# Soft mixture of experts behind attention: W1 applied ahead of the gather

## The chip, the core and the metric

The kernel runs on one core of one Trainium2 chip. The core has a matrix engine (PE in the profile, its weight loads in a line of their own, PEld), a vector engine (DVE), a scalar engine (ACT), GpSimd (POOL), and SyncE (SP), which here only issues DMAs. Each engine works through its own list of instructions in order; semaphores order the engines against each other. The metric is the time of one execution on the device, in microseconds, as the median over runs.

## The reference, cut to what matters

Input is x with 2 sequences of 1024 rows of 256 numbers. First comes causal attention with 16 heads (4 key and value heads of width 128, rotary positions), a residual and a layer norm; then a soft mixture of 16 experts with 128 slots each, a residual and a layer norm. The change is in the second half:

```
x_ln    = layernorm(x) * gamma + beta                       # 1024 x 256 for each sequence
x_n     = l2norm(x_ln) * scale;  mu_n = l2norm(mu, 0)
logits  = einsum('bnd,des->bnes', x_n, mu_n)                # 16 experts x 128 slots
dispatch = softmax(logits, over the rows n)
combine  = softmax(logits, over all e, s)
slot_in  = einsum('bnd,bnes->besd', x_ln, dispatch)         # the gather: 256 numbers a slot
h        = gelu(einsum('besd,edh->besh', slot_in, W1) + b1) # 64 numbers a slot
slot_out = einsum('besh,ehd->besd', h, W2) + b2
out      = einsum('bsd,bns->bnd', slot_out, combine)        # the spread
```

All of it is in float32. The matrix engine has two ways for that here: plain float32 operands, for which the compiler issues two products with a weight load each, and operands of type float32r, which are split by hand into a high and a low part and multiplied in three products (high by high, high by low, low by high).

## The kernel before

The kernel has two stages, one after the other. `attend` (lines 215 to 970) takes the first 841 us. At its end it also prepares the rows of sequence 0 for the experts: it normalises them, scales each to length one times `scale`, turns them and stores both parts in `xT` (`row_unit`, `turn_unit`, `unit_hi`, `unit_lo`).

`experts` (lines 1170 to 1848) goes through 32 steps s, one for each expert of sequence 0 and then of sequence 1. Four steps make a unit u; j is the step's place in its unit. Each engine's list comes from one plan, `plan_experts` (lines 973 to 1151): the order of the `put` calls is the order in which every engine meets its own instructions.

What a step does, by its names in the plan:

- `logits` (PE, 12 products of 128x512): the 1024 logits of each slot, into `ring`, which has room for one step. `top` (DVE) takes the largest, `exp` (ACT) the exponentials for the dispatch, `keep` (ACT) a copy for the combine. The next `logits` wait for `keep`, so there is a loop from step to step.
- `turn` (PE, 8 transposes): the exponentials with rows on the partitions, in two halves. `turned_hi` (ACT) and `turned_lo` (DVE) split them into `dispatch`.
- `gather` (PE), after every second step for a pair of experts: 48 products of 128x256 of the split rows `row_parts` with the split `dispatch`. `gathered` (DVE) multiplies by 1/sum, which `wide_inverse` (PE) and `inverse_taken` (DVE) have spread over the partitions.
- Once a unit: `hidden` (PE), the product of the four gathered experts with W1, `gelu` (ACT), `output` (PE), the product with W2, and `slot_hi`, `slot_lo` (DVE). `peaks`, `wide` (PE), `shift` (POOL), `weight`, `weight_hi` (ACT), `weight_lo_a` and `weight_lo_b` (POOL, DVE) make the combine weights; `spread` (PE, 12 products of 128x258 a row tile) and `combine` (DVE) apply them, one unit later.

`split_rows` splits the rows of a sequence at its start: `rows_hi` on ACT, `rows_lo` on DVE. The plan does it in step 0 and again after the last `gather` of sequence 0, between the first `logits` of sequence 1 and their `top`. W1 of a unit is loaded by SyncE, the first at the start of `experts`. The psum tile `small` has two banks, which `gather`, `hidden` and `output` take in turn; `free_small` waits for who empties the bank.

Of the kernel before, what the change touches and what calls it, by code (L numbers as in the profile page):

```python
# [22 lines left out]
def plan_attention(sequences, heads, groups):  # L23
# [118 lines left out]
    for step, (H, w, p) in enumerate(flow):  # L142
# [72 lines left out]
def attend(shared, gamma_d, beta_d, row_scale_d, nc, y_sb, slot_vectors, mu_loaded, mu_d, x_d, wq_d, wk_d, wv_d, wo_d, head_scale_d, cos_d, sin_d, ident_d, hidden_d):  # L215
# [51 lines left out]
    with ExitStack() as ctx:  # L267
# [13 lines left out]
        norms, inv_mu, ffn_scale = (shared[name] for name in ("norms", "inv_mu", "scale"))  # L281
# [105 lines left out]
        def _(sp):  # L387
            sp.dma_start(ident[:, :], ident_d).then_inc(ident_loaded, 16)
            sp.dma_start(y_sb[:, 0:TILES, :], x_rows[0]).then_inc(x_loaded[0], 16)
            for kind, *which in plan:  # L390
# [31 lines left out]
                if kind == "turn_exps" and tuple(which) == (2, 0, 0):  # L422
# [3 lines left out]
                    sp.dma_start(ffn_scale[:, :], row_scale_d.rearrange("(a d) -> a d", a=1).broadcast_to([P, 1])).then_inc(row_consts_loaded, 16)  # L426

# [154 lines left out]
        def _(act):  # L582
# [3 lines left out]
            for kind, *which in plan:  # L586
# [110 lines left out]
                if kind == "corner":  # L697
# [5 lines left out]
                    nc.scalar.activation(corner[:, slot % 2, :], turned[:, n % 2, PAIR:3 * P], ACT.Copy).then_inc(done[kind], 1)  # L703
                if kind == "diag_hi":
                    tile = tuple(which)
                    n, slot = flow_at[tile], slot_at[tile]
                    act.wait_ge(done["turn_exps"], n + 1)
# [17 lines left out]
        def _(dve):  # L725
# [18 lines left out]
            for kind, *which in plan:  # L744
# [4 lines left out]
                if kind == "mu_inv":  # L749
                    dve.wait_ge(done["mu_norms"], 1)  # L750
                    step(nc.vector.tensor_scalar(norms[:, :], norms[:, :], L2_EPS, None, ALU.max))
                    settle()
                    nc.vector.reciprocal(inv_mu[:, :], norms[:, :]).then_inc(done[kind], 1)
# [28 lines left out]
                if kind == "row_scale":  # L782

                    dve.wait_ge(done["row_length"], 1)
                    dve.wait_ge(row_consts_loaded, 3 * 16)
                    step(nc.vector.tensor_scalar(row_std[:, :], row_std[:, :], L2_EPS, None, ALU.max))
                    settle()
                    step(nc.vector.reciprocal(row_factor[:, :], row_std[:, :]))
                    settle()
                    nc.vector.tensor_scalar(row_factor[:, :], row_factor[:, :], ffn_scale[:, 0:1], None, ALU.mult).then_inc(done[kind], 1)  # L790
# [51 lines left out]
                if kind == "diag_lo":  # L842
                    tile = tuple(which)
                    n, slot = flow_at[tile], slot_at[tile]
                    dve.wait_ge(done["corner"], slot + 1)
# [127 lines left out]
def plan_experts(sequences, experts, tiles):  # L973
# [46 lines left out]
    def split_rows(b):  # L1020
        put(("rows_hi", b, 0), ("rows_hi", b, 1))
# [31 lines left out]
    for s in range(total + 3):  # L1053
# [6 lines left out]
        if changed:  # L1060
            put(("hidden", v))
            spread(v - 1, (4, 5))
# [869 lines left out]
```

## Time and profile before

| what | value |
|---|---|
| median of 3 runs | 1248.53 us (1247.53 to 1248.81) |
| the profiled execution's own time | 1247.83 us |
| its span, first to last instruction | 1245.5 us |
| PE busy | 1172.1 us (94%), 8096 products |
| DVE busy | 815.2 us (65%) |
| ACT busy | 789.5 us (63%) |
| POOL busy | 697.2 us (56%) |
| mean granted clock of PE | 0.985 |

The span is what the profile's lines add up to; about 2.3 us of the execution lie around it. A busy share is an average over both stages. The lines of one engine are in order, so a chain of waits can be followed back from the last instruction: it tells which engine held the time at each moment.

### The profile page before, as it was taken

Reading aid. Unit: us, or ns where it says so; the run is one execution under the profiler, and the core shown is the slowest. Engines: PE = TensorE matmul, PEld = TensorE weight load, DVE = VectorE, ACT = ScalarE, POOL = GpSimd, SP = SyncE. Lnnn points to the kernel's source line nnn. Section 1 sums busy time; section 2 is a strip of 40 time slices with the busy share of each in tenths; the row PEclk is TensorE's granted clock in tenths of the full one; section 3 lists DMA queues with packets and bytes.
Section 4 is the critical chain, followed back from the end, with each engine's and each line's share of the span. In section 5 each row is a group of like instructions: output and inputs, shape, how many; then the busy total and the mean of one; then the engine's idle time right before and its main releaser. Section 6 shows DMA issues by size and latency. Waiting matters only on the chain. (4 is left out here: it accounts for less than half of the span.)

```text
span 1245.5 us, 23595 instructions
## 1 busy us (share of the span) xinstructions
PE 1172.1 (94%) x8096; PEld 1080.2 (87%) x8096; DVE 815.2 (65%) x1900; ACT 789.5 (63%) x1634; POOL 697.2 (56%) x473
## 2 busy tenths in 40 slices
PE   4999999999999999999899999987899999989996
PEld 3798998899989998999899899986799988888986
DVE  5565675666676677567656666775666666776666
ACT  2666666666676677777676667654678757556552
POOL 2766767657756674777855675401457534436430
PEclk9999999999999999999999999998899999999999
DMA  3231211121111211121111211101001101001101
GB/s 97 81 107 44 56 31 43 31 57 43 31 27 47 56 27 31 43 56 31 44 30 46 54 27 27 27 1 31 26 14 32 30 9 31 15 26 47 31 10 34
DMA packets 48772, 47.57 MB, mean 38 GB/s; under 512 B 13064, under 2 KB 43272, under 8 KB 48400
## 3 DMA queue, kind: packets, MB, share of 16 engines
q1 hardware_dynamic: 48368, 45.99, 14.3%
q8 instruction: 67, 1.10, 0.4%
q14 instruction: 49, 0.40, 0.1%
q10 hardware_dynamic: 288, 0.07, 0.0%
HBM read 24.03 MB, written 2.10 MB: 21 GB/s over the span
## 5 line engine op out<-in xcount | busy, mean ns | idle before, releaser
L529 PE MATMUL ring<-kT,qT 128*128 128x384 f32 (+5 forms) x1152 | 245.9, 349 | 9.7 <-ACT exps L694 3.8
L694 ACT ACTIVATE exps<-ring,neg_max 128x128 f32<-128x128 f32 (+7 forms) x256 | 189.4, 743 | 59.5 <-DVE neg_max L834 58.8
L834 DVE CUSTOM_DVE_ANT_0 ring<-ring,hidden 128x128 f32<-128x128 f32 (+7 forms) x256 | 191.5, 768 | 33.3 <-PE ring L529 32.6
L529 PEld LDWEIGHTS ring<-kT,qT 128*128 128x128 f32 x1152 | 186.7, 190 | 22.6 <-issue 4.9
L715 ACT ACTIVATE exp_parts<-turned 128x512 fp32r<-128x512 f32 x192 | 114.5, 597 | 132.3 <-PE turned L544 111.3
L565 PE MATMUL mix<-exp_parts,v_parts 128*128 128x256 f32 x1152 | 183.9, 295 | 0.4 <-DVE exp_parts L853 0.4
L544 PE MATMUL turned<-ident,exps 128*128 128x128 f32 x1152 | 178.5, 273 | 5.4 <-DVE diag_parts L847 3.0
L544 PEld LDWEIGHTS turned<-ident,exps 128*128 128x128 f32 x1152 | 141.2, 141 | 24.0 <-issue 4.3
L853 DVE TENSOR_TENSOR exp_parts<-turned,exp_parts 128x512 fp32r<-128x512 f32 x192 | 131.8, 686 | 32.7 <-ACT exp_parts L715 32.4
L565 PEld LDWEIGHTS mix<-exp_parts,v_parts 128*128 128x128 f32 x1152 | 148.8, 189 | 0.6 <-DVE exp_parts L853 0.6
L959 POOL TENSOR_TENSOR cos_part<-taken,cos_sb 128x1024 f32<-128x1024 f32 x38 | 91.3, 2402 | 98.6 <-ACT taken L662 98.6
L847 DVE TENSOR_TENSOR diag_parts<-turned,diag_parts 128x256 fp32r<-128x256 f32 x128 | 54.0, 422 | 123.8 <-ACT diag_parts L708 123.5
L962 POOL TENSOR_TENSOR rotated<-rotated,sin_sb 128x1024 f32<-128x1024 f32 x38 | 91.2, 2400 | 76.7 <-DMA rotated<-taken 76.7
L1392 PE MATMUL ffn_ring<-xT,ffn_mu 128*128 128x512 f32 x384 | 105.4, 427 | 2.9 <-POOL ffn_mu L1857 2.5
L577 PE MATMUL ring<-wo_sb,mixed 128*128 128x256 f32 x768 | 106.1, 287 | 1.5 <-DVE mixed L840 1.2
L868 DVE SCALAR_TENSOR_TENSOR y_sb<-ring,inv_sum,y_sb 128x256 f32<-128x256 f32 x256 | 105.7, 475 | 0.4 <-PE ring L577 0.3
L577 PEld LDWEIGHTS ring<-wo_sb,mixed 128*128 128x128 f32 x768 | 96.3, 190 | 2.5 <-DVE mixed L840 1.8
L1424 PE MATMUL ffn_small<-ffn_dispatch,ffn_row_parts 128*128 128x256 f32 x768 | 98.0, 284 | 0.2
L1392 PEld LDWEIGHTS ffn_ring<-xT,ffn_mu 128*128 128x128 f32 x384 | 75.7, 204 | 21.4 <-POOL ffn_mu L1857 2.7
L966 POOL TENSOR_TENSOR cos_part<-cos_part,rotated 128x1024 f32<-128x1024 f32 x38 | 91.1, 2397 | 5.4
L1424 PEld LDWEIGHTS ffn_small<-ffn_dispatch,ffn_row_parts 128*128 128x128 f32 x768 | 93.5, 188 | 0.7 <-DVE ffn_dispatch L1718 0.7
L840 DVE TENSOR_TENSOR mixed<-mix,mixed 128x256 fp32r<-128x256 f32 x128 | 53.4, 418 | 57.5 <-ACT mixed L722 56.8
(208 smaller groups left out, 2266.2 us busy)
## 6 DMA issues: line engine op xcount, KB each, us to landing
rotated<-taken SPq DMA_DIRECT2D x76, 256.0 KB, 3.7
raw_q<-in_L_attn_Wq_dram SPq DMA_DIRECT2D x32, 128.0 KB, 3.6
raw_o<-in_L_attn_Wo_dram SPq DMA_DIRECT2D x32, 128.0 KB, 3.3
ffn_mu_next<-in_L_ffn_mu_dram SPq DMA_DIRECT2D x28, 128.0 KB, 2.4
y_sb<-in_L_attn_x_dram SPq DMA_DIRECT2D x2, 1024.0 KB, 6.9
exps_and_mu<-in_L_ffn_mu_dram SPq DMA_DIRECT2D x1, 2048.0 KB, 9.8
ffn_w_sb<-in_L_ffn_W_dram SPq DMA_DIRECT2D x16, 128.0 KB, 2.5
ffn_w_sb<-in_L_ffn_W_dram SPq DMA_DIRECT2D x8, 256.0 KB
```

Of the source, the lines that this page charges most:

```text
L529: last = nc.tensor.matmul(ring_cols(item, half * BANK, piece), qT[:, H % QUERIES, a, i * P:(i + 1) * P], kT[:, G % 2, m, half * piece:(hal ...
L544: last = nc.tensor.transpose(bank[:, k * P:(k + 1) * P], exp_row(w, i)[:, j * P:(j + 1) * P], ident[:, :])
L565: last = nc.tensor.matmul(mix[:, window % 2, 0:PAIR], v_parts[:, G % 2, a, j * P:(j + 1) * P], parts[:, m, half * PAIR:(half + 1) * PAIR], ...
L577: last = nc.tensor.matmul(ring_cols(item, t * D, D), mixed[:, window % 2, a, t * P:(t + 1) * P], wo_sb[:, H % 2, m, :], start=k == 0, stop ...
L694: nc.scalar.activation(dst, tile, ACT.Exp, bias=neg_max[:, H % 2, i:i + 1], scale=-1.0, accum_out=row_sum[:, H % 2, i:i + 1]).then_inc(don ...
L715: nc.scalar.activation(exp_parts[:, slot % HELD, 0, :], turned[:, n % 2, :], ACT.Copy).then_inc(done[kind], 1)
L834: nc.vector.tensor_tensor_reduce(tile, tile, later, -1.0, 3.0e38, ALU.add, ALU.min, neg_max[:, H % 2, i:i + 1]).then_inc(done[kind], 1)
L853: nc.vector.tensor_tensor(exp_parts[:, slot % HELD, 1, :], turned[:, n % 2, :], exp_parts[:, slot % HELD, 0, :].bitcast(F32), ALU.subtract ...
L868: last = nc.vector.scalar_tensor_tensor(y_row, ring_cols(("output", H, w), t * D, D), inv_sum[:, H % 2, i:i + 1], y_row, ALU.mult, ALU.add)
L959: nc.gpsimd.tensor_tensor(part, taken[:, :], cos_sb[:, :], ALU.mult).then_inc(done[kind], 1)
L1392: last = nc.tensor.matmul(ring[:, half * BANK:(half + 1) * BANK], mu[:, g % 3, a, c, :], rowsT[:, m, c, half * BANK:(half + 1) * BANK], st ...
L1424: last = nc.tensor.matmul(small_at_item(("gather", pair, 0))[:, c * 2 * S:(c + 1) * 2 * S], row_parts[:, a, t, c * P:(c + 1) * P], dispatc ...
```

## The change

The product with W1 is taken ahead of the gather. For each unit the rows are multiplied by the four W1 of the unit (`fold`: in four parts of two row tiles each, 12 products of 128x256 a part), from the unit-length rows in `xT` and a split W1; `folded_a` (ACT) and `folded_b` (DVE) multiply by the row's length and store. The gather then works on 64 columns an expert: 16 plain float32 products a pair, the first expert's result on partitions 0 to 63, the second's on 64 to 127, in turn. `hidden` goes; `gelu` reads what `gathered` has scaled. `dispatch` is no longer split: `turned_a` (ACT) copies one half, `turned_b` (DVE) the other. `row_parts` and `split_rows` go. The folds of a unit stand one in a step, from j = 1 of the unit before, except at the start of a sequence, where all four stand behind the first `logits`. The first W1 is loaded in the attention, into `units`. The scalar `scale` moves to `inv_mu`, with its sign kept at the rows. In the attention, `corner` and `diag_hi` share one signal.

```diff
-            plan.extend([("corner", H, w, p), ("diag_hi", H, w, p), ("diag_lo", H, w, p)])
+            plan.extend([("diag_hi", H, w, p), ("diag_lo", H, w, p)])
...
+                if kind == "turn_exps" and tuple(which) == (28, 0, 0):
+                    sp.wait_ge(done["turn_unit"], TILES // 2)
+                    for c in range(KT):
+                        sp.dma_start(units[:, c, :].rearrange("p (e h) -> p e h", e=4),
+                                     w1_d[0:4, c * P:(c + 1) * P, :].rearrange("e p h -> p e h")).then_inc(shared["w1_first_loaded"], 16)
...
+                    step(nc.vector.tensor_scalar(sign[:, :], ffn_scale[:, :], 0.0, 2.0, ALU.is_ge, ALU.mult))
+                    settle()
+                    step(nc.vector.reciprocal(inv_mu[:, :], norms[:, :]))
+                    step(nc.vector.tensor_scalar(sign[:, :], sign[:, :], -1.0, None, ALU.add))
+                    settle()
+                    step(nc.vector.tensor_tensor(ffn_scale[:, :], ffn_scale[:, :], sign[:, :], ALU.mult))
+                    settle()
+                    nc.vector.tensor_scalar(inv_mu[:, :], inv_mu[:, :], ffn_scale[:, 0:1], None, ALU.mult).then_inc(done[kind], 1)
...
-    def split_rows(b):
-        put(("rows_hi", b, 0), ("rows_hi", b, 1))
+    def split_w1(u):
+        if u < units:
+            put(("w1_hi", u), ("w1_lo", u))
+
+    def fold(u, i):
+        if u < units and u % 4:
+            put(("fold", u, i), (taker(i), u, i))
+
+    def begin(g):
+
+        u = g // 4
+        put(("logits", g), *[("fold", u, i) for i in range(4)])
+        put(("top", g), (taker(0), u, 0), ("exp", g), (taker(1), u, 1), ("keep", g), (taker(2), u, 2))
+        put(("run", g), ("inverse", g), (taker(3), u, 3))
+
+    def taker(i):
+
+        return "folded_b" if i in (0, 3) else "folded_a"
...
-                put(("turn", s, half), ("turned_hi", s, half), ("turned_lo", s, half))
+                put(("turn", s, half), ("turned_b" if half else "turned_a", s, half))
...
-            put(("gather", s // 2, 0))
+            put(("gather", s // 2))
+        if j == 1 and live:
+            put(("gathered", s // 2))
+            fold(u + 1, 0)
...
+        if j == 3 and live:
+            put(("gathered", s // 2))
+            fold(u + 1, 2)
+        if j == 2 and live:
+            fold(u + 1, 1)
+        if j == 0 and live:
+            fold(u, 3)
...
         if change:
-            put(("logits", s + 1))
-            split_rows(1)
-            put(("rows_lo", 1, 0), ("rows_lo", 1, 1))
-            put(*[(kind, s + 1) for kind in ("top", "exp", "keep", "run", "inverse")])
+            put(("gelu", u))
+            begin(s + 1)
...
+        if j == 0:
+            split_w1(u + 1)
...
+                if kind == "fold":
+
+                    u, i = which
+                    pe.wait_ge(done["w1_lo"], u + 1)
+                    if u == PER:
+                        pe.wait_ge(done["unit_lo"], TILES // 2)
+                    free_small(item)
+                    for half in range(2):
+                        t = 2 * i + half
+                        for n, (c, a, m) in enumerate(passes):
+                            last = nc.tensor.matmul(small_at_item(item)[:, half * UNIT * H:(half + 1) * UNIT * H],
+                                                    rowsT[:, a, c, t * P:(t + 1) * P], w1_parts[:, m, c, :],
+                                                    start=n == 0, stop=n == len(passes) - 1)
+                    last.then_inc(done[kind], 1)
...
                     for t in range(TILES):
...
+                        for k in range(2):
+                            at_k = 2 * (pair % 2) + k
+                            last = nc.tensor.matmul(small_at_item(item)[k * H:(k + 1) * H, 0:S], folded[:, u % 2, t, at_k * H:(at_k + 1) * H],
+                                                    dispatch[:, t, k, :], start=t == 0, stop=t == TILES - 1)
                     last.then_inc(done[kind], 1)
...
+                    for half in range(2):
+                        t = 2 * i + half
+                        last = nc.scalar.activation(folded[:, u % 2, t, :], small_at_item(("fold", u, i))[:, half * UNIT * H:(half + 1) * UNIT * H],
+                                                    ACT.Copy, scale=lengths[:, u // PER, t:t + 1])
+                    last.then_inc(done[kind], 1)
...
-                    act.wait_ge(done["hidden"], v + 1)
+                    act.wait_ge(done["gathered"], 2 * v + 2)
...
+                    for k in range(2):
+                        rows_k = slice(k * H, (k + 1) * H)
+                        last = nc.vector.tensor_tensor(gathered[:, 2 * (pair % 2) + k, :], small_at_item(("gather", pair))[rows_k, 0:S],
+                                                       inverse_wide[rows_k, k, :], ALU.mult)
...
+                if kind == "w1_lo":
+                    (u,) = which
+                    pool.wait_ge(done["w1_hi"], u + 1)
+                    nc.gpsimd.tensor_tensor(w1_parts[:, 1, :, :], w1_of(u),
+                                            w1_parts[:, 0, :, :].bitcast(F32), ALU.subtract).then_inc(done[kind], 1)
```

## Rows read from the trace of the kernel before

**Rows 1.** The page's first part: busy us, share of the span, instructions
```profile
PE 1172.1 (94%) x8096; PEld 1080.2 (87%) x8096; DVE 815.2 (65%) x1900; ACT 789.5 (63%) x1634; POOL 697.2 (56%) x473
```

**Rows 2.** Chain of waits, steps 28 and 29: start us, us, what
```profile
1168.87 0.87 PE ffn_turned L1402 x8
1169.74 1.94 PE ffn_small L1436 x16
1171.68 3.00 PE ffn_ring L1392 x12
1174.68 5.75 PE ffn_spread L1486 x48
...
1182.15 0.88 PE ffn_turned L1402 x8
1183.03 2.80 PE ffn_ring L1392 x12
...
1186.04 5.76 PE ffn_small L1424 x48
```

**Rows 3.** Groups by line and shape: busy us, mean ns, idle before
```profile
L1424 PE MATMUL ffn_small<-ffn_dispatch,ffn_row_parts 128*128 128x256 f32 x768 | 98.0, 284 | 0.2
...
L1718 DVE TENSOR_TENSOR ffn_dispatch<-ffn_turned,ffn_dispatch 128x512 fp32r<-128x512 f32 x64 | 41.2, 685 | 16.4 <-ACT ffn_dispatch L1513 16.3
L1880 POOL TENSOR_TENSOR ffn_kept<-ffn_kept,ffn_peak_wide 128x1024 f32<-128x1024 f32 x16 | 40.5, 2561 | 39.3 <-DVE ffn_peak_wide L1801 20.4 <-ACT ffn_peak_wide L1606 18.8
...
L1436 PE MATMUL ffn_small<-ffn_gathered,ffn_w_sb 128*64 128x128 f32 x128 | 15.7, 276 | 0.8 <-DVE ffn_gathered L1741 0.8
...
L1761 DVE TENSOR_TENSOR ffn_row_parts<-rows,ffn_row_parts 128x1024 fp32r<-128x1024 f32 x4 | 8.3, 2113 | 0.4 <-ACT ffn_row_parts L1507 0.4
...
L1801 DVE COPY ffn_peak_wide<-ffn_turned 128x512 f32<-128x512 f32 x8 | 5.5, 692 | 14.9 <-PE ffn_turned L1464 14.9
```

**Rows 4.** Weight loads in the same view: 128 columns, then 64 columns
```profile
L1424 PEld LDWEIGHTS ffn_small<-ffn_dispatch,ffn_row_parts 128*128 128x128 f32 x768 | 93.5, 188 | 0.7 <-DVE ffn_dispatch L1718 0.7
...
L1436 PEld LDWEIGHTS ffn_small<-ffn_gathered,ffn_w_sb 128*64 128x64 f32 x128 | 13.8, 137 | 2.7 <-DVE ffn_gathered L1741 2.3 <-issue 0.4
```

**Rows 5.** Evictions of 128x256 and 128x512 on ACT, same view
```profile
L708 ACT ACTIVATE diag_parts<-turned 128x256 fp32r<-128x256 f32 x128 | 49.6, 388 | 0.0
...
L1513 ACT ACTIVATE ffn_dispatch<-ffn_turned 128x512 fp32r<-128x512 f32 x64 | 34.8, 592 | 30.6 <-PE ffn_turned L1402 30.5
```

**Rows 6.** Chain of waits, step 2: logits, largest, exponentials, copy kept
```profile
870.03 2.82 PE ffn_ring L1392 x12
872.88 1.24 DVE ffn_neg_max L1700
874.38 1.31 ACT ffn_exps L1573 x2
875.71 1.12 ACT ffn_kept L1584
```

**Rows 7.** Windows: stretch, us, busy of PE, PEld, DVE, ACT, POOL, PEclk, DMA
```profile
849.20:889.60 40.40, 34.01 (x196) 29.56 (x197) 28.23 (x60) 21.86 (x33) 6.43 (x5) 0.88 0.03 7
889.60:931.30 41.70, 40.21 (x271) 36.14 (x269) 25.62 (x43) 29.95 (x47) 23.10 (x14) 0.96 0.10 27
931.30:975.60 44.30, 44.11 (x319) 40.71 (x318) 27.68 (x47) 34.38 (x63) 28.95 (x18) 1.00 0.09 25
...
1011.40:1031.70 20.30, 17.08 (x126) 15.28 (x126) 12.35 (x14) 5.31 (x8) 12.10 (x5) 1.00 0.08 20
1031.70:1074.50 42.80, 41.34 (x277) 37.35 (x278) 31.16 (x58) 28.16 (x41) 13.26 (x8) 0.96 0.07 20
...
1201.10:1236.00 34.90, 32.70 (x212) 29.52 (x210) 22.52 (x48) 10.99 (x15) 6.74 (x2) 1.00 0.00 1
```

**Rows 8.** Timeline of SyncE's queue around head 28: start us, us, issue
```profile
737.25 1.08 SPq L421 DMA_DIRECT2D raw_o<-in_L_attn_Wo_dram  x1
758.96 0.47 SPq L416 DMA_DIRECT2D rotated<-taken  x1
```

More of the change, by code:

```diff
@@ L696, in _ @@
                                          ).then_inc(done[kind], 1)
-                if kind == "corner":
+                if kind == "diag_hi":
                     tile = tuple(which)
@@ L702, in _ @@
                         act.wait_ge(done["weigh"], flow_at[diagonals[slot - 2]] + 1)
[L703 to L707, printed above, removed]
+                    nc.scalar.activation(corner[:, slot % 2, :], turned[:, n % 2, PAIR:3 * P], ACT.Copy)
                     nc.scalar.activation(diag_parts[:, slot % 2, 0, :], turned[:, n % 2, 0:PAIR], ACT.Copy).then_inc(done[kind], 1)
@@ L1047, in early @@
             put(("inv_3", 0))
-    put(("mu_hi", 0), ("mu_lo", 0), ("mu_hi", 1), ("mu_lo", 1))
-    put(("logits", 0), ("top", 0), ("exp", 0), ("keep", 0), ("run", 0), ("inverse", 0))
+    split_mu(0)
+    split_w1(0)
+    split_mu(1)
+    begin(0)
     split_mu(2)
@@ L1077, in plan_experts @@
         if ripe and j == 0:
-            if not changed:
-                put(("hidden", v))
             if last_unit:
                 put(("weight", v, 1), ("weight", v, 0))
-            put(("gelu", v))
+            if not changed:
+                put(("gelu", v))
         if ahead and not change:
@@ L1192, in count @@
         return at[(kind, *which)] + 1
-    SMALL = ("gather", "hidden", "output")
+    SMALL = ("gather", "fold", "output")
     TURNED = ("turn", "turn_unit", "peaks", "wide", "wide_inverse")
-    small_fills = [item for item in plan if item[0] in SMALL and (item[0] != "gather" or item[2] == 0)]
+    small_fills = [item for item in plan if item[0] in SMALL]
     small_at = {item: n for n, item in enumerate(small_fills)}
@@ L1321, in _ @@
                     sp.dma_start(mu_next[:, g % 2], mu_d.rearrange("(c p) e s -> p c e s", p=P)[:, :, g % E, :]).then_inc(done[kind], 16)
-                if kind == "hidden" and which[0] + 1 < UNITS:
-                    sp.wait_ge(done["hidden"], which[0] + 1)
+                if kind == "w1_lo" and 0 < which[0] < UNITS - 1:
+                    sp.wait_ge(done["w1_lo"], which[0] + 1)
                     load_w1(which[0] + 1)
@@ L1346, in free_small @@
                         pe.wait_ge(done["gathered"], count("gathered", which[0]))
-                    if kind == "hidden":
-                        pe.wait_ge(done["gelu"], count("gelu", *which))
+                    if kind == "fold":
+                        taken_by = "folded_b" if which[1] in (0, 3) else "folded_a"
+                        pe.wait_ge(done[taken_by], count(taken_by, *which))
                     if kind == "output":
@@ L1428, in _ @@
-                if kind == "hidden":
-                    (v,) = which
-                    pe.wait_ge(done["gathered"], 2 * v + 2)
-                    pe.wait_ge(w1_loaded, (v + 1) * KT * 16)
-                    free_small(item)
-                    for k in range(UNIT):
-                        for c in range(KT):
-                            last = nc.tensor.matmul(small_at_item(item)[0:H, k * S:(k + 1) * S], w1_sb[:, c, k, :],
-                                                    gathered[:, c, k, :], start=c == 0, stop=c == KT - 1)
+                if kind == "fold":
+                    u, i = which
[10 more added lines that the diff above has]
+                    last.then_inc(done[kind], 1)
```

135 lines of the change are left out of this document (69 added, 66 removed).

## The prediction

> **What bounds the kernel now.** I read the page's first part, then the chain of waits, then the groups by line and shape, then windows of the expert stage. PE is busy 94% of the span, DVE 65% [rows 1]. The average hides where PE is not the bound, so the chain counts: in a settled unit it runs through PE alone, each piece starting where the last one ended [rows 2]. The step with j = 0 takes 13.28 us (1168.87 to 1182.15), the one with j = 1 takes 9.65 us (1182.15 to 1186.04 + 5.76). In the window of the settled unit 2 PE is idle 0.2 of 44.3 us; in units 0, 1 and 4, and where the sequence changes, it is idle 6.4, 1.5, 1.5 and 3.2 us, with a granted clock of 0.88 to 0.96 in the first three [rows 7]. So in the experts a microsecond off PE is a microsecond off the time, down to the loop from step to step. That loop is logits 2.82, largest 1.24 and a small scaling before the next start at 874.38, exponentials 1.31, kept copy 1.12 [rows 6]: 2.9 us from the end of the logits to the end of the exponentials, 4.0 to the end of the copy.
>
> **The change, part by part.**
>
> *The old products.* A pair's gather is 48 products in 5.76 us, 120 ns each [rows 2]. `hidden` is 16 in 1.94 us, and the logits behind it take 3.00 instead of 2.80 [rows 2]: leaving the 64-column form costs 0.20. Per unit, 2 x 5.76 + 1.94 + 0.20 = 13.66 us go.
>
> *The folds.* They have the gather's shape (128x128 weights, 256 columns moving, float32r), so 12 x 120 ns = 1.44 us a part, 5.76 a unit.
>
> *The narrow gather* has no row of its own. It is 16 written products a pair, 32 on PE (float32 goes as two, as `hidden`'s 128 for 64 written show [rows 3]), each of `hidden`'s shape: 64 weight columns, 128 columns moving. From above: 1.94 us for 16 is 121 ns each with the drain at the end, 109 without (the 0.20 taken off), so 32 x 109 = 3.5 us if each product waits for the one before. From below: what holds 109 ns is the moving data, not the loads. A load of 64 columns is 51 ns shorter than one of 128 (137 against 188 [rows 4]), so 64 columns take PE some 51 to 55 ns. `hidden` can't use that, as all its products go through the same columns; the new products change between the two halves of the columns. If both halves stream at once the loads are the bound: 32 x 55 = 1.8 us. The nearest row by shape is `hidden`'s, by the resource that is left over it is the loads'. I take 1.8, as the order of the products leaves the other half free at every second one, and keep 3.5 as the other end. The Trainium skill ("TensorE: Matmul & The Clock Gate", Part 3: Packing small matmuls) says that products on different column groups run at the same time and gives 2.38 times for three of them; no row here shows it, and by it the gather would take about the 1.8 us taken above.
>
> *One settled unit.* j = 0: -1.94 - 0.20 + 1.44 = -0.7. j = 1: PE has 0.87 turn + 2.80 logits + 0.21 + 1.8 + 1.44 = 7.1, but the loop comes in: logits end at 3.7, the inverse row and its copy 0.6, largest and scaling 1.5, exponentials 1.3, in all 7.2 to 7.4; so 7.4, -2.3. j = 2: +1.44, and 0.2 because the kept copy is now later than the turn: +1.65. j = 3: -5.76 + 1.8 + 1.44 + 0.1 = -2.4, with the peaks covering the loop. Sum -3.7 a unit. With 3.5 us a gather: -0.7, -0.7, +1.5, -0.8 = -0.7.
>
> *Units 1, 2, 4, 5, 6*: 5 x -3.7 = -18.5. In units 1 and 4 folds fill waits for the exponentials and `hidden` leaves a step which the loop holds: of the 3.0 us idle and 3.4 lost to the clock (0.04 of 84.5) [rows 7] I take 3.7. Sum -22.2.
>
> *Unit 0.* Two gathers, 2 x -3.96 = -7.9; three folds of unit 1, one of them hidden in the step without a gather, +2.9; of 6.4 idle and 4.8 lost to the clock [rows 7] I take 3.7. Sum -8.7. In front of it stand unit 0's own four folds, 5.76 us, of which the 2.9 us wait for the first exponentials hides half: +2.9.
>
> *Unit 3, first three steps*: -0.7 for j = 0, and -0.6 for the rest, where ACT is full with the next sequence's rows. *Change of sequence*, 20.3 us: PE's 17.1 [rows 7] loses 3.96 and 1.94 and gains 5.76, and the wait for the split rows goes (the 128x1024 low part at 2.11 us each [rows 3], in front of the first `top`): 17.0 with 0.5 idle, -2.8. `gelu` moves in front of that first exponential; DVE's `top` covers it. *Unit 7, first three steps*: no folds, -0.7 - 2.3 + 0.2 = -2.8. *The tail*, 34.9 us [rows 7]: gather -3.96, `hidden` -1.94, but ACT's `gelu` with its table loads is then late by 2.4: -3.5.
>
> *Form changes.* 16 gathers leave the narrow form where 8 `hidden` did (their 0.20 is counted above). 16 x 0.20 = 3.2; in the eight steps that the loop holds it is mostly hidden: +2.
>
> *DVE, ACT, POOL* lie beside PE. DVE loses 64 low parts of 685 ns for 32 copies of 692 [rows 3] and gains 32 pairs of 128x256 evictions, about 0.4 us each like ACT's 388 ns [rows 5]; half of the pairs are ACT's, which loses 32 of 592 [rows 5]. Where that cover fails, see the third rival. `w1_lo` on POOL is half as wide as a 2.56 us shift [rows 3], so 1.3 us once a unit, behind `mu_lo` and ahead of `weight_lo_a`; its fold comes one step later. If it is late, PE stands at most 1.3 us, 7 times. New waits in the lists: on DVE `folded_b` waits for its fold ahead of `run` and `inverse`, needed only a step later; on ACT `folded_a` waits ahead of `mu_hi` and the next `turned_a`, but behind `exp` and `keep`, which end later than the fold; `w1_hi` waits for a fold that stands before the spread of the same step. On PE a fold waits for one of two banks of `small`, whose last taker in each case is in the step before.
>
> *Moved W1 load.* Two DMAs on SyncE at head 28, after the queue's 737.25 and before its next issue at 758.96 [rows 8]: 20 us free, and the `turn_unit` waited for was over. At the start of the experts there are as many W1 loads as before. Taken as nothing; behind it a late swap would cost the length of two issues, some 2 us. `w1_hi` and `w1_lo` of unit 0 run during the first logits. Later loads on SyncE wait for `w1_lo`, with `mu_load` queued behind them, which has two steps to spare.
>
> *Attention.* The shared signal spares a wait which `diag_hi` outlasts: nothing. Four small DVE operations at head 12 are each shorter than a 0.39 us eviction [rows 5]: at most 1.6 us, taken as nothing, as PE's queued products cover them.
>
> **Sum:** 2.9 - 8.7 - 22.2 - 1.3 - 2.8 - 2.8 - 3.5 + 2.0 = -36.4. Against the execution's own 1247.83 us (span 1245.5 and 2.3 around it): 1211.4. The median of the runs is 0.7 higher: 1212.
>
> **Rivals.**
>
> *The halves take turns* (3.5 us a gather). For it: all products of `hidden`'s shape run one behind the other, and nothing in the trace runs two at once. Five units at -0.7 with 4.0 of waits -7.5, unit 0 -5.3, opening +2.9, unit 3 -1.1, change -1.1, unit 7 -2.6, tail -3.3, form changes +2: about -16, so 1232.
>
> *DVE's order holds the steps.* The halves stream at once, but steps with j = 1 stay near 8.5 us, as four slot operations stand before `turned_b` and `top` on DVE, and those with j = 3 near 10: some 1.1 + 0.7 us, seven units, and a few us in the unit with the late layer norm: -22, so 1226. Against it: DVE is busy only 27.7 of 44.3 us in unit 2 [rows 7], before it loses the low parts.
>
> *Each change of half drains PE*: slower. There are 256 changes (16 a gather). At `hidden`'s 0.20 us for leaving its form, 51 us on the -16: +35, so 1283; it decides from 16/256 = 0.063 us a change on. Against it: 0.20 is the price of another form, and both halves have the same one. The Trainium skill ("TensorEngine Tiling (Array Packing)", Key Properties) says that changing the mode drains the engine, and changing the tile does not; on the mode the 0.20 agrees, on the tile no row speaks.
>
> **How the numbers follow.** At once: 0.60, own range 1204 to 1219. In turns: 0.22, 1226 to 1238. DVE's order: 0.11, 1219 to 1230. Drain: 0.05. No change, because the waits only move: 0.02. The range 1204 to 1233 takes in the third case whole and just over half of the second; what it leaves out (0.10 of the second, 0.07 of the last two, a few hundredths below) is 2 in 10. 0.2% (2.5 us) is about what a measurement of this kernel can tell from no change. Faster 0.93, same 0.02, slower 0.05.
>
> **What would show it.** In the chain, a gather of 32 in 1.8 to 2.0 us right, 3.5 wrong; folds of 12 in 1.44; steps with j = 1 near 7.4, j = 2 near 11.1, j = 3 near 9.3, j = 0 near 12.6; no wait of a fold for `w1_lo`; logits behind a gather's turn at 2.80. Wrong altogether if PE shows idle time inside the gathers.

## The result, and the profile after

The changed kernel takes 1244.20 us (median of 10 runs, 1242.57 to 1245.49), the kernel before 1248.91 beside it: 0.9961 of the time, 95% interval 0.9951 to 0.9971. It is faster, by 4.7 us and not by 36. The predicted 1212 and the range up to 1233 are missed. The profiled execution took 1244.05 us, its span is 1241.9; before, the span was 1245.5, so the two traces differ by 3.5.

The page's first part, after, against [rows 1]: busy us, share of the span, instructions.

```profile
PE 1149.9 (93%) x8096; PEld 1055.3 (85%) x8096; DVE 821.8 (66%) x1902; ACT 785.9 (63%) x1638; POOL 709.7 (57%) x481
```

PE has 22 us less to do, and most of that came back as idle time. Lines of the kernel after: L1437 `turn`, L1427 `logits`, L1460 `fold`, L1476 `gather`, L1526 `spread`, L1486 `output`, L1944 `shift`, L1916 `mu_lo`. The chain of waits in step 28, which answers to [rows 2], and a gather from the same view:

```profile
1063.12 1.90 PE ffn_small L1476 x32
...
1165.32 1.06 PE ffn_turned L1437 x8
1166.39 2.75 PE ffn_ring L1427 x12
1169.14 1.43 PE ffn_small L1460 x12
1170.58 5.76 PE ffn_spread L1526 x48
1176.34 1.73 PE ffn_small L1486 x8
```

A gather of 32 products takes 1.90 us where 48 took 5.76 and where I had taken 1.8; a fold 1.43. This step lasts 12.58 us (forecast 12.6). So the price of the products was right. The windows show where it went wrong: from one unit's first `turn` to the next one's (units 1, 2, 4, 5, 6, and the tail from the last step's `turn`), us, busy of PE, PEld, DVE, ACT, POOL, PEclk, DMA, against [rows 7] and, for units 5 and 6 of the kernel before, the second block:

```profile
890.08:932.62 42.54, 37.82 (x271) 32.75 (x269) 28.90 (x44) 29.12 (x46) 25.78 (x15) 0.92 0.10 26
932.62:976.75 44.13, 41.48 (x316) 36.90 (x317) 29.12 (x48) 34.60 (x62) 31.88 (x19) 1.00 0.10 25
...
1030.29:1067.31 37.02, 36.14 (x283) 32.47 (x281) 27.94 (x54) 22.05 (x31) 13.02 (x9) 1.00 0.12 30
1067.31:1118.26 50.95, 43.77 (x319) 39.70 (x317) 40.08 (x68) 30.05 (x45) 23.40 (x13) 0.93 0.10 21
1118.26:1165.32 47.06, 42.33 (x316) 38.22 (x317) 33.67 (x54) 27.01 (x42) 22.35 (x13) 0.96 0.13 40
1195.69:1232.00 36.31, 30.70 (x180) 27.15 (x178) 22.77 (x47) 10.65 (x14) 6.69 (x2) 0.86 0.00 1
```
```profile
1074.50:1122.50 48.00, 44.62 (x318) 40.77 (x317) 34.64 (x67) 29.72 (x43) 20.11 (x12) 1.00 0.09 23
1122.50:1168.70 46.20, 44.32 (x318) 40.96 (x317) 31.39 (x55) 27.06 (x40) 20.87 (x12) 1.00 0.16 47
```

Unit 4, which has little GpSimd work (13.0 us), went from 42.8 to 37.0 us. Units 1 and 2 kept their length within 1 us, with PE now idle 4.7 and 2.7 us; units 5 and 6 and the tail are longer than before. Three places show what PE waits for.

*Step 5.* Chain of waits, then GpSimd's timeline:

```profile
892.04 8.00 POOL ffn_kept L1944 x3
900.04 1.68 POOL ffn_mu L1916
...
901.76 5.49 PE ffn_ring L1427 x12
```
```profile
889.67 10.36 POOL L1944 TENSOR_TENSOR ffn_kept<-ffn_kept,ffn_peak_wide 128x1024 f32<-128x1024 f32 x4 [8.10 <-DVE ffn_peak_wide L1860]
900.00 2.40 POOL L1916 TENSOR_TENSOR ffn_mu<-ffn_mu_next,ffn_mu 128x256 fp32r<-128x256 f32 x2
```

The logits need `mu_lo`, which stands in GpSimd's list behind four shifts. PE comes sooner than before, GpSimd does not; the logits wait 3.4 us, and then take 5.49 us instead of 2.8, as the granted clock fell to half in the idle time (from 900.7 to 907.5). The same place before, on GpSimd's timeline and in the chain of waits:

```profile
897.95 0.72 POOL L1857 TENSOR_TENSOR ffn_mu<-ffn_mu_next,ffn_mu 128x256 fp32r<-128x256 f32 x1
```
```profile
899.71 4.58 PE ffn_ring L1392 x12
```

There `mu_lo` ended 1.04 us before its logits began, the smallest margin of any step but the first (these logits, too, ran at half clock in part, from 899.9 to 903.3). Now it ends 2.7 us later, counted from the unit's first `turn` (11.6 against 8.9 us). One of these microseconds is of another kind: this `mu_lo` takes 1.71 us instead of 0.72, beside DVE's `run`, which ends at 901.12.

*Head 12, in the attention.* DVE's timeline, then GpSimd's: start, length.

```profile
359.87 0.25 DVE L757 RECIPROCAL inv_mu<-norms 128x16 f32<-128x16 f32 x1
360.04 0.10 DVE L758 TENSOR_SCALAR sign<-sign 128x1 f32<-128x1 f32 x1
360.18 2.08 DVE L760 TENSOR_TENSOR scale<-scale,sign 128x1 f32<-128x1 f32 x1
362.29 0.55 DVE L762 TENSOR_SCALAR inv_mu<-inv_mu,scale 128x16 f32<-128x16 f32 x1
362.75 0.68 DVE L862 TENSOR_TENSOR exp_parts<-turned,exp_parts 128x512 fp32r<-128x512 f32 x1
```
```profile
359.89 2.35 POOL L975 TENSOR_TENSOR cos_part<-cos_part,rotated 128x1024 f32<-128x1024 f32 x1
```

The product of two single columns (L760) takes 2.08 us, to the end of GpSimd's operation (362.24). Behind it waits `exps_lo` (L862), and PE's products behind that: the transposes of the attention run 0.2 us behind those of before just ahead of this place, 4.2 just behind it, and 3.3 to 4.2 from there to the end. The granted clock is half from 364.8 to 368.2. The timeline of the kernel before has an operation of this kind at the same head, one that both kernels have, beside a GpSimd operation that ends at 359.63:

```profile
357.52 2.15 DVE L751 TENSOR_SCALAR norms<-norms 128x16 f32<-128x16 f32 x1
```

*The tail.* Chain of waits:

```profile
1202.52 3.39 POOL exps_and_mu L1944
...
1208.30 1.29 ACT ffn_hidden_h L1647 x4
...
1209.63 3.78 PE ffn_small L1486 x8
1213.41 5.02 PE ffn_spread L1526 x24
```

`gelu` (L1647) stands in ACT's list behind two weights that wait for GpSimd's shifts. The `hidden` products that once filled this time are gone; PE idles 5.1 us and then runs at half clock (0.50 during the output products).

### The profile page after: what moved, and what is told of

It is laid out like the page before. It is cut to its first block and busy times, and to the rows that moved or that the text cites. A ratio compares the mean times of both kernels' runs of the same rounds, so it can differ in the third digit from the quotient of the medians.

```text
span 1241.9 us, 23545 instructions
## 1 busy us (share of the span) xinstructions
PE 1149.9 (93%) x8096; PEld 1055.3 (85%) x8096; DVE 821.8 (66%) x1902; ACT 785.9 (63%) x1638; POOL 709.7 (57%) x481
## 5 line engine op out<-in xcount | busy, mean ns | idle before, releaser
L862 DVE TENSOR_TENSOR exp_parts<-turned,exp_parts 128x512 fp32r<-128x512 f32 x192 | 131.9, 687 | 33.5 <-ACT exp_parts L717 33.3
L1427 PE MATMUL ffn_ring<-xT,ffn_mu 128*128 128x512 f32 x384 | 103.0, 420 | 6.7 <-POOL ffn_mu L1916 5.9
L1526 PE MATMUL ffn_spread<-ffn_slots,ffn_weights 128*128 128x258 f32 x672 | 90.8, 295 | 6.6 <-DVE ffn_mixed L1867 3.2
L1427 PEld LDWEIGHTS ffn_ring<-xT,ffn_mu 128*128 128x128 f32 x384 | 74.6, 201 | 24.3 <-POOL ffn_mu L1916 6.4
L1526 PEld LDWEIGHTS ffn_spread<-ffn_slots,ffn_weights 128*128 128x128 f32 x672 | 87.6, 201 | 8.4 <-DVE ffn_weights L1838 3.6
```

What stands on the lines that cost most here:

```text
L862: nc.vector.tensor_tensor(exp_parts[:, slot % HELD, 1, :], turned[:, n % 2, :], exp_parts[:, slot % HELD, 0, :].bitcast(F32), ALU.subtract ...
L1427: last = nc.tensor.matmul(ring[:, half * BANK:(half + 1) * BANK], mu[:, g % 3, a, c, :], rowsT[:, m, c, half * BANK:(half + 1) * BANK], st ...
L1526: last = nc.tensor.matmul(spread_ps[:, t % 2, 0:WIDE], weights[:, a, k, t * P:(t + 1) * P], slots[:, m, k, :], start=k == 0 and n == 0, st ...
```

## The experiments

**Theory A:** PE's gain is lost to GpSimd, in two ways: work queued in its list behind the shifts is late for a quicker PE (the first way), and DVE operations whose operands lie in SBUF stand still while a GpSimd operation runs (the second). **Rival B:** DVE's own list holds the steps. **Rival C:** the clock falls by itself. Theory D came with the traces: ACT's list holds the steps with j = 3. Each kernel was timed beside the kernel before, whose median was 1248.7 to 1250.9; a ratio is to that. The time up to the first `turn`, with the same work in the changed kernel and in runs 2 to 7, differs by 3 us from one execution to another (854.7 to 857.8), so steps are compared by their lengths, from `turn` to `turn`.

**1. Sign and scale later** (1241.21 us, 0.9927, 0.9911 to 0.9943)
```
 if kind == "row_vary":
     ...
+    sign, sign - 1, scale * sign, inv_mu * scale   # the four operations, moved from "mu_inv"
```


> Edit: the four added small DVE operations of head 12 (sign, sign minus one, the product of scale and sign, the product with inv_mu) move to the place of row_vary, 1 head after the last head of the sequence, where DVE next waits for a root from ACT. Nothing else. Theory A (a DVE operation with its operands in SBUF stands still while a GpSimd operation runs, and the added ones stand ahead of exps_lo): the transposes of head 12 fall back by about 0.3 us instead of 4.1, the half clock behind them goes, and the kernel is 3 to 4 us faster than the changed one: about 1240.7, 0.9934 of the kernel before. Rival (the loss at head 12 comes from the merged corner and diag_hi on ACT, or from the clock by itself): the 4.1 us stay, 1244. If the operations only carry their stall to the new place, also 1244, with the loss there.


The transposes stay between 0.57 behind those of before (head 12) and 0.46 (head 13): the fall of 4 us is gone, and 3.0 us of the time. The clock is full from 360 to 370 (0.83 in the changed kernel). As A says; the trace shows it more surely than the time does (see run 13).

**2. `mu_lo` ahead of the shifts** (1235.88 us, 0.9890, 0.9877 to 0.9903)
```
     if j == 3 and live:
         put(("wide", u, 0), ("widened_a", u), ("wide", u, 1), ("widened_b", u))
+        split_mu(s + 3)          # mu_hi, mu_lo; elsewhere as before
         put(*[("shift", u, k) for k in range(4)] ...)
```


> Edit: in steps with j = 3, mu_hi and mu_lo of step s + 3 stand ahead of the four shifts of the unit instead of behind them (on ACT behind widened_a instead of behind folded_a). Nothing else. Theory A (GpSimd's list: mu_lo, queued behind 10.4 us of shifts, is late for the logits now that PE comes sooner): the 3.4 us wait of logits(6) for mu_lo goes, with the half clock behind it (5.49 instead of 2.8 us for these logits); step 5 falls from 13.7 to about 8 and the kernel by 3 to 7 us against the changed one: about 1239.5, 0.9925 of the kernel before; the shifts end 1.2 us later, which may give 1 us back where the exponentials of the weights wait. Rival B (DVE's own list sets these steps, the wait for mu_lo only shows last): another wait takes its place within 1 us, 1243 to 1244.


8.3 us, more than expected. Step 5 falls from 13.71 to 8.87, and step 24 from 17.44 to 14.39, which I had not foreseen. No operation is saved; an order in GpSimd's list, which is busy 57% of the span, was worth 8 us (`mu_hi` moved with it on ACT, but in step 5 the chain above runs through GpSimd).

**3. Short shifts** (1227.96 us, 0.9817, 0.9804 to 0.9831)
```
-    kept(v, k) - peak_wide                      # GpSimd, 128x1024
+    kept(v, k)[:, 0:128] - peak_wide[:, 0:128]  # all units but the last
```


> Edit: GpSimd's shift subtracts the peak from 128 of the 1024 columns only, in all units but the last; the other 896 columns go unshifted into the exponential, so the output is another one. It takes about 2.2 us off each of 28 GpSimd operations and nothing off any other engine. Theory A (GpSimd's shifts hold mu_lo, w1_lo, weight_lo_a in its own list, and DVE operations on SBUF operands beside it): the steps 5, 10, 14, 21, 22 and 24 come down towards the lengths of settled steps (7.4, 11.1, 12.6, 7.4, 11.1, 12.6), together 12 to 20 us: 1224 to 1232, 0.98 to 0.987 of the kernel before. Rival B (DVE's own list): no more than 4 us, 1240 to 1244. Rival C (the clock falls by itself, whatever the waits): the half-clock windows stay as many (10), 1240 to 1244.


16.2 us, in the range of A and four times B's bound. Against C, the granted clock falls to half 5 times from the first `turn` on, 8 times in the changed kernel. Steps 5, 10 and 24 take 9.17, 11.26 and 12.57 (13.71, 12.70, 17.44). Steps 14 and 22, which I had also named, stay at 14.8. The edit shortens the queue and what DVE stands beside at once, so it doesn't part the two ways. Step 22 shows the second once more. DVE's timeline there, then GpSimd's:

```profile
1085.15 0.18 DVE L1888 RECIPROCAL ffn_inv<-ffn_mixed 128x8 f32<-128x8 f32 x1
1085.37 2.06 DVE L1890 TENSOR_TENSOR ffn_inv<-ffn_inv 128x8 f32<-128x8 f32 x1
1087.46 0.66 DVE L1892 TENSOR_TENSOR ffn_inv<-ffn_inv,ffn_mean_var 128x8 f32<-128x8 f32 x1
```
```profile
1084.93 2.47 POOL L1925 TENSOR_TENSOR ffn_weights<-ffn_kept,ffn_weights 128x1024 fp32r<-128x1024 f32 x1 [4.43 <-ACT ffn_weights L1670]
1087.36 0.74 POOL L1916 TENSOR_TENSOR ffn_mu<-ffn_mu_next,ffn_mu 128x256 fp32r<-128x256 f32 x1
```

Two products of eight numbers a partition each last to the end of the GpSimd operation beside them (1087.4, 1088.1).

**4. The halves in turn** (1248.76 us, 0.9996, 0.9988 to 1.0004)
```
-    for t in range(TILES):
-        for k in range(2):
+    for k in range(2):
+        for t in range(TILES):
```


> Edit: the gather's products of the first expert of a pair all stand ahead of those of the second, so that no two neighbours go through different halves of the columns. The same products, the same loads. If the halves do stream at once in the changed kernel: a gather of 32 takes 3.4 to 3.6 us in the chain instead of 1.90, so PE has 16 x 1.6 = 26 us more work; by theory A (much of PE's gain is already lost to waits for GpSimd) only 10 to 18 us of it show, 1254 to 1262, 1.004 to 1.011 of the kernel before. If PE's work were still what sets every step, all 26: 1270. If the halves took turns already: no change, 1244.


Chain of waits of this kernel, one of its gathers:

```profile
1184.02 3.26 PE ffn_small L1476 x32
```

The halves do stream at once: 1.90 us becomes 3.26 when neighbours share a half. In the changed kernel the products start in twos, 6 to 7 ns apart, with 102 to 103 ns to the next two, so 55 ns a product; on one half they start 109 ns apart. But PE's 16 x 1.36 = 21.8 us more cost only 4.6, less than I expected: units 1 and 2 grow by 0.3 and 0.2 us, units 5 and 6 even shrink by 1.8 and 1.9, units 0 and 4 and the change of sequence grow by 2.6, 1.8 and 1.4. In the changed kernel four fifths of what the halves save on PE buy nothing.

**5. `gelu` first in the tail** (1239.11 us, 0.9910, 0.9893 to 0.9926)
```
+    put(("gelu", v))
     if last_unit:
         put(("weight", v, 1), ("weight", v, 0))
-    put(("gelu", v))
```


> Edit: behind the last expert, on ACT, gelu stands ahead of the exponentials of weight(7,1) and weight(7,0) instead of behind them. Nothing else; as many table loads. Theory A for the tail (gelu, and with it PE's output products, stands in ACT's list behind weights that wait for GpSimd's shifts of 6.7 us): gelu starts some 5 us sooner, PE's idle 5.14 us ahead of the output products shrinks and the products run at full clock, but the four weights then end the shifts' way, so spread(7) starts 2 to 4 us sooner: 1240 to 1242 of the changed kernel's 1244.2, 0.993 to 0.995 of the kernel before. Rival (the tail hangs on the shifts and the weights, gelu only fills): another wait of the same length in front of spread(7), 1244 or more.


5.1 us, a little more than expected. In the chain of waits, `gelu` now starts 0.03 us behind DVE's `gathered`, and the output products run at full clock:

```profile
1205.94 0.30 DVE ffn_gathered L1807
1206.27 1.29 ACT ffn_hidden_h L1647 x4
1207.60 1.99 PE ffn_small L1486 x8
```

**6. `faded` behind `exp` and `keep`** (1240.91 us, 0.9928, 0.9910 to 0.9946)
```
     if j == 3 and live:
         put(("peaks", u, 0), ...)
-        if u % 4: put(("fade", u), ("faded", u))
     if ahead and not change:
         put(("exp", s + 1), ("keep", s + 1))
+    if j == 3 and live and u % 4: put(("fade", u), ("faded", u))
```


> Edit: fade (DVE) and faded (ACT) of a unit stand behind exp and keep of the next step instead of ahead of them. Nothing else. Theory D (in steps with j = 3 the next exponentials stand in ACT's list behind faded, which waits for the two peak reductions on DVE, so PE's gain in these steps is lost to the list): steps 7, 11, 23 and 27 fall from 10.46, 10.93, 11.11 and 11.1 to 9.5 to 9.9, like step 19, which has no faded and takes 9.54: together 4 to 5.5 us, 1239 to 1240, 0.992 to 0.993 of the kernel before. Rival (GpSimd, by theory A, or the peaks' own turn on PE set these steps): they stay within 0.3 us, 1243 to 1244.


The steps do what D says: 9.44, 9.87, 9.72, 9.73 for 7, 11, 23, 27, in all 4.8 us less. Steps 9, 13 and 15 give 1.0, 0.5 and 1.6 back and step 10 gains 1.0, so the time falls by 3.3, under the expected 4. In the changed kernel's chain of waits in step 27 the exponentials (L1626) start only behind both peak reductions (L1845), `fade` and `faded`:

```profile
1160.71 1.21 DVE ffn_peak L1845 x2
...
1161.95 0.18 DVE ffn_fade L1854
...
1162.15 0.04 ACT ffn_fade L1653
...
1162.26 0.04 ACT ffn_exps L1626
```

**7. Two of four shifts on DVE** (1255.34 us, 1.0037, 1.0021 to 1.0054)
```
-    put(*[("shift", u, k) for k in range(4)])
+    put(("shift", u, 0), ("shift_last", u, 1), ("shift", u, 2))   # shift_last: DVE
     ...
+    put(("shift_last", u, 3))                                      # behind run, inverse
```


> Edit: in all units, not in the last alone, the shifts of experts 1 and 3 of a unit are DVE's instead of GpSimd's, the first behind widened_b, the second behind run and inverse. The whole of each row is shifted. GpSimd's shifts come down from 10.4 to 5.2 us a unit, DVE has 2 x 1.23 more, 34 more in all, if none of them is held. Theory A (GpSimd's list and its holds set the units 1, 2, 5 and 6): 6 to 12 us faster than the changed kernel, 1232 to 1238, 0.987 to 0.992 of the kernel before, with step 5 near 9. Rival B (DVE's own list sets these steps): DVE gets longer, so 1244 to 1252.


11 us slower, where I expected 6 to 12 faster; that is nearer to B's range than to mine. Steps 5, 9 and 21 do come down (8.29, 7.38, 7.41), so GpSimd's list was the holder there. But the second way takes more: a shift on DVE takes 2.2 us on average, not 1.23, and GpSimd's take 3.4 instead of 2.6, as each stands for the other. The chain of waits between steps 27 and 28, `run`, the shift and the copy that the gather needs:

```profile
1174.12 2.82 DVE ffn_run L1768
...
1177.01 3.27 DVE ffn_kept L1835
1180.31 0.69 DVE ffn_dispatch L1774
```

Five of the steps with j = 0 went from 12.6 or less (step 4: 7.2) to 12.2 to 17.4. My sum for this run priced the moved work as if DVE were alone, the mistake of the prediction once more. For B it speaks only so far: DVE's list can become the holder, once GpSimd stretches what is in it.

**8. The kernel before with short shifts** (1243.33 us, 0.9949, 0.9934 to 0.9965)

The edit of run 3, on the kernel before.


> Edit: the kernel before, with GpSimd's shift on 128 of 1024 columns in all units but the last (the other 896 go unshifted, so the output is another one), as in the third run. If GpSimd held the changed kernel because PE came sooner, it holds the kernel before in few places (steps 21, 22 and 24, which are 1.0, 2.9 and 2.0 us over their like): 3 to 6 us faster, 1243 to 1246, 0.995 to 0.998 of the kernel before, against 16.2 us in the changed kernel. If the shifts always cost the same, whatever PE does: about 16 us here too, 1233.


5.8 us, above all from the change of sequence (20.3 to 18.0) and step 24 (15.29 to 13.28); steps 21 and 22, which I had named too, keep their length. The same edit gives the changed kernel 16.2. The shifts were nearly covered before and are not now.

**9 to 12. The orders together.** Run 9 has the edits of runs 1, 2, 5 and 6; run 10 all but the one of 6; run 11 those of run 9 and the halves in turn; run 12 is the kernel before with those of 2, 5 and 6.


> Edit: the changed kernel with the four orders of the earlier runs together: sign and scale at row_vary's place, mu_lo ahead of the shifts, gelu ahead of the last unit's weights, faded behind exp and keep. No operation is added or left out. If the change's gain was lost at separate places (theory A with the list of ACT beside it), the four gains add up: 3.0 + 8.3 + 5.1 + 3.3 = 19.7 under the changed kernel, 1224 to 1227, 0.980 to 0.983 of the kernel before. If one resource (GpSimd's sum of work) stands behind all four, what one frees the next takes: 1231 to 1236.

> Edit: as the run before, without the one of faded (fade and faded stay ahead of exp and keep). If the gains add up: 1244.2 - 16.4 = 1228, 0.983 of the kernel before, and the run before is 3 us under it. If faded's place matters only through GpSimd's list, both are the same within 1 us.

> Edit: the four orders, and the gather's products ordered by expert, so that neighbours go through the same half of the columns (a gather of 32 takes 3.26 us instead of 1.90). In the changed kernel as it is this costs 4.6 us of the 16 x 1.36 = 21.8 that PE has more. If lists off PE hid the gather's gain, and the four orders take them away, the halves are worth more here: 10 to 16 us over the run with the four orders alone, 1235 to 1242. If the gather is off the path for another reason, 4 to 6 us again, 1229 to 1232.

> Edit: the kernel before with three of the four orders (mu_lo ahead of the shifts, gelu ahead of the last unit's weights, faded behind exp and keep; sign and scale are not in it). If PE set the kernel before nearly everywhere, these orders give it little: 3 to 8 us, 1241 to 1246, 0.993 to 0.998 of the kernel before; then the change is worth 15 to 20 us between kernels that both have the orders, against 4.7 between those that were timed. If the orders are worth the same with any products on PE, about 16 us, 1232, and the change stays at 4 to 5.

| run | us | ratio | 95% interval |
|---|---|---|---|
| 9, the four orders | 1221.67 | 0.9774 | 0.9760 to 0.9787 |
| 10, without `faded` | 1224.36 | 0.9800 | 0.9786 to 0.9814 |
| 11, four orders, halves in turn | 1233.95 | 0.9876 | 0.9860 to 0.9892 |
| 12, before, three orders | 1250.09 | 1.0008 | 0.9997 to 1.0018 |

The gains add up, and a little more: 22.5 us under the changed kernel, where single runs sum to 19.7. The place of `faded` is worth 2.7 us here (10 less 9). Run 9 beats both kernels. The halves are worth 12.3 us here against 4.6 there (11 less 9). And the orders give the kernel before nothing, less than I expected: these lists did not hold it, with PE busy 94% of its span. Between kernels with orders that suit them the change is worth 27 to 28 us. Windows of run 9 for units 1, 2, 5, 6 and the tail:

```profile
886.48:923.54 37.06, 35.46 (x270) 30.94 (x269) 26.98 (x44) 28.87 (x45) 26.83 (x15) 1.00 0.12 30
923.54:966.78 43.24, 41.03 (x319) 36.84 (x317) 29.45 (x48) 34.71 (x61) 32.09 (x19) 1.00 0.10 25
...
1057.48:1107.66 50.18, 43.87 (x318) 39.91 (x317) 38.55 (x68) 29.90 (x44) 22.97 (x13) 0.93 0.10 22
1107.66:1150.36 42.70, 40.70 (x319) 36.81 (x317) 31.98 (x54) 27.14 (x41) 23.84 (x13) 1.00 0.15 45
1180.67:1209.20 28.53, 27.02 (x179) 23.64 (x178) 22.55 (x47) 10.44 (x14) 6.75 (x2) 1.00 0.00 1
```

Where the waits went, the granted clock is 1.00 (units 1 and 6 and the tail: 0.92, 0.96, 0.86 in the changed kernel); in unit 5, where they stayed, it is 0.93 as in the changed kernel. So in these windows the clock followed the idle time: C falls, though the half clock adds to the price of a wait where it follows one, as in step 5.

**13. The product of scale and sign in another form** (1242.41 us, 0.9928, 0.9910 to 0.9947)
```
-    tensor_tensor(ffn_scale, ffn_scale, sign, mult)
+    tensor_scalar(ffn_scale, ffn_scale, sign[:, 0:1], mult)   # same place, one tensor and a column
```


> Edit: at head 12 the product of scale and sign (128x1) is written as an operation with a tensor and a scalar column (as the sign itself is) instead of one with two tensors. Place, order and number of operations stay. If a DVE operation that reads two tensors from SBUF is the one that stands while GpSimd runs: it takes 0.1 us instead of 2.08; the product with inv_mu behind it (128x16) took 0.55 and may stand in its place till GpSimd's operation ends, since the 128x16 maximum, with one tensor, took 2.05 beside GpSimd: then nothing is gained, 1244; if it does not, exps_lo comes 1.9 us sooner and the kernel is 2 to 3 us faster, 1241.5. If any DVE operation on SBUF stands, the 128x1 product stands as before: 2.08 us in the trace.


DVE's timeline at head 12, then GpSimd's:

```profile
361.45 0.21 DVE L760 TENSOR_SCALAR scale<-scale,sign 128x1 f32<-128x1 f32 x1
361.70 1.84 DVE L762 TENSOR_SCALAR inv_mu<-inv_mu,scale 128x16 f32<-128x16 f32 x1
```
```profile
361.16 2.35 POOL L975 TENSOR_TENSOR cos_part<-cos_part,rotated 128x1024 f32<-128x1024 f32 x1
```

The product no longer stands, and the next operation (128x16) stands in its place to the end of GpSimd's (363.51). The transposes still fall back by 4.4 us at head 12. The time is 1.8 us under the changed kernel's, which I can't explain by the edit; the trace, of an execution of 1246.11 us, shows no gain in it. The ratio is that of run 1 (0.9927). So some 2 us of a median can come from elsewhere, and the 4 us of run 1 rest on the place of its transposes, not on its median.

**14. Run 9 with GpSimd short in units 4 and 5** (1211.88 us, 0.9685, 0.9665 to 0.9706)
```
-    N columns   # GpSimd's shift and weight_lo_a
+    (128 if v in (4, 5) else N) columns
```


> Edit: the run with the four orders, in which GpSimd's shift and weight_lo_a of units 4 and 5 take 128 of 1024 columns (the rest of these shifts and low parts is left out, so the output is another one). With the four orders steps 20 to 24 take 64.7 us, where settled steps would take 53.3. If GpSimd holds the late layer norm's operations on DVE (finish, vary_3, normal_3) and nothing else is in the way: 7 to 11 us faster than with the four orders, 1211 to 1215, 0.970 to 0.973 of the kernel before. If DVE's own list or ACT's table loads for the root set these steps: no more than 3 us, 1219 to 1222.


9.8 us, in A's range. Windows of steps 20 to 23 and of step 24, which took 50.18 and 14.48 us in run 9:

```profile
1059.82:1101.66 41.84, 40.80 (x319) 36.84 (x318) 32.08 (x68) 29.90 (x44) 9.48 (x13) 1.00 0.11 26
1101.66:1114.21 12.55, 12.55 (x90) 11.79 (x89) 8.44 (x16) 10.31 (x16) 4.92 (x7) 1.00 0.13 44
```

DVE's busy time in these five steps falls from 50.23 to 40.52 us with as many instructions, and only GpSimd's were shortened: 10 us of it was standing beside GpSimd.

## Why the prediction was wrong

Lengths against the kernel before, worked out from the starts of `turn` in each trace (in run 14 GpSimd leaves out columns of two units). The sum's +2.0 for form changes has no row:

| stage | predicted | changed kernel | run 9 | run 14 |
|---|---|---|---|---|
| up to the first `turn` | +2.9 | +6.6 | +2.4 | +4.7 |
| unit 0 | -8.7 | -6.2 | -5.6 | -5.6 |
| units 1, 2, 4, 5, 6 | -22.2 | -1.2 | -12.7 | -23.0 |
| unit 3, first three steps | -1.3 | +0.4 | +0.6 | +0.6 |
| change of sequence | -2.8 | -3.0 | -3.0 | -3.0 |
| unit 7, first three steps | -2.8 | -2.0 | -2.1 | -2.0 |
| last step and tail | -3.5 | +1.9 | -5.9 | -5.9 |

**Right:** the price of the products. The gather took 1.90 us (1.8 taken, 3.5 the other end), the fold 1.43, and steps without such waits came out as worked out: 12.6 for j = 0, 7.24 to 7.38 for j = 1, 11.13 for j = 2 (forecast 12.6, 7.4, 11.1). The Trainium skill ("TensorE: Matmul & The Clock Gate", Part 3: Packing small matmuls) has 2.38 times for three column groups of 32; run 4 shows 3.26 / 1.90 = 1.72 for two of 64. The reason that I gave for the 1.8, the loads as the bound at 55 ns each, is not shown: the loads, too, start in twos 6 to 7 ns apart, and each half still takes 109 ns a product, so two halves at once give 55 as well. The number was right by either. Leaving the narrow form costs about 0.20 us, as taken: 203 ns from the start of a gather's last product to that of the next one, and 1.62 us for the fold behind the gather of step 5 instead of 1.43. The rivals "in turns" and "drain" are out. Folds waited for `w1_lo` 1.2 us in all, as little as I had taken.

**Wrong:** the step "DVE, ACT, POOL lie beside PE". I weighed DVE's busy share and the length of `w1_lo`, and asked whether `w1_lo` itself would be late; I did not ask when the last operation in front of `mu_lo` ends, though four shifts a unit at 2.56 us, 10.2 in all, stand in [rows 3] and the margin of `mu_lo` before was 1.04 us. The units 1, 2, 4, 5 and 6 missed their sum by 21 us; orders (runs 2 and 6) and shorter GpSimd work in two units (run 14) brought them to -23.0, the forecast being -22.2. PE waited behind three things: the wait in GpSimd's list (run 2), the standing of DVE's operations (run 14), and ACT's list (run 6). Run 4 shows the same from the other end: 21.8 us more on PE cost 4.6. The rival "DVE's order" had j = 3 near 10, and that part came true, by ACT's list (run 6): `faded` was missing in my sum "with the peaks covering the loop", while step 19, without it, takes 9.54 (forecast 9.3).

**Wrong:** "four small DVE operations ... at most 1.6 us, taken as nothing". They cost 4 us at their place (run 1). Sized by their own length, they were priced without what runs beside them, though the 128x16 operation in front of them took 2.15 us in the kernel before.

**Mis-sized:** the tail. `gelu` is late not by 2.4 us of table loads but by the shifts in front of the weights in its list; with that order mended the last step and tail give 4.4 (run 5) and 5.9 (run 9), more than forecast.

**Open:** unit 0 gives 2.5 to 3 us less than forecast, unit 3 gives nothing, and unit 2 keeps 43.2 us in run 9 with GpSimd busy 32 of them; in run 3, with short shifts, it took 42.0. I tried nothing on these alone. That run 14 lands on the 1212 of the prediction is in part chance, as the table's rows differ both ways and the run leaves work out.

## What to carry to other kernels

When the engine that sets the time gets quicker, ask of each other engine's list when the operation that it needs next will end, not how busy that engine is: a busy share of 57% hid 8 us in an order. Look for the smallest margin in the trace at hand. Price a small vector operation by what runs on GpSimd at its place, and look for a place where nothing does. If a large cut in the bounding engine's work moves little, undo the cut for a moment (run 4): if that costs little as well, the time is in the lists, and reordering them gives it back.

## What the runs showed of the hardware

In the rows shown, a DVE operation with two tensors in SBUF that met a running GpSimd operation stood till that one ended, however small: 2.08 us for 128x1, 2.06 for 128x8, 2.82 for a `run` that otherwise takes 1.23. So did a 128x16 operation with one tensor and a scalar (1.84 in run 13, 2.15 before), while 128x1 in that form (0.10 to 0.21) and reciprocals (128x16 in 0.25) passed. Operations that read PSUM passed too: in run 3 `slot_lo` took its 0.69 us at 1077.10, inside a pair of GpSimd operations that ran from 1075.79 to 1080.50. The Trainium skill ("SBUF — State Buffer", Who interferes with whom) says that the two engines share a pair of ports as an exclusive lock, that a DVE operation with two SBUF inputs contends with a GpSimd operation that reads SBUF, that one in a mode that uses both ports contends with GpSimd, and, of that mode, that whoever issues first has the pair for the whole instruction while the other is blocked. The rows agree, for two inputs as well, and also in the other direction (GpSimd's shift 3.4 us instead of 2.6 in run 7, `mu_lo` 1.71 instead of 0.72).

Products of 64 weight columns on alternating halves of the array started in twos, 6 to 7 ns apart, two in 109 to 110 ns; on the same half one started every 109 ns.
